# Keys and values of the second, third and fourth batch made in the prologue of the first and kept in DRAM

## The diff under test

For batches 1 to 3 the stages `k`, `v` and `ksplit` are left out. In their place stand stages of the prologue: `ek` (keys) and `ev` (values) on TensorE, ScalarE and GpSimd, `ec` (loads of `ctx`), `es` (stores of keys) and `ew` (stores of values) on the DMA queue of SyncE. They use buffers that the prologue does not need yet (`PT`, `T`, a part of `k_st`, the banks `ps` and `pt`), so the first score, the first maximum and the first evacuation wait for them. ScalarE evacuates each tile of keys twice (whole, and as its high half), GpSimd subtracts, and GpSimd adds the bias of the values. The values of batch 1 go straight into `vas[1]`; those of 2 and 3 go to `v_d` and are read back by a new stage `vin` in the batch before.

```diff
+EARLY = 3
+SHIFTED = ("ctx_loaded", "k_high", "k_low", "k_out", "v_half")
...
+    ("vin",): {"sp": -600},
...
+BEFORE = {
+    ("ec", 3): {"sp": -1604}, ("es", 1): {"sp": -1603}, ("es", 2): {"sp": -1602}, ("ew", 2): {"sp": -1601}, ("es", 3): {"sp": -869}, ("ew", 3): {"sp": -604},
+    ("ek", 1, 0): {"pe": -1910, "act": -1910, "pool": -1914}, ("ek", 1, 1): {"pe": -1898, "act": -1896, "pool": -1910},
+    ("ev", 1, 0): {"pe": -1898, "act": -1896, "pool": -1910}, ("ev", 1, 1): {"pe": -1898, "act": -1896, "pool": -1910},
+    ("ek", 2, 0): {"pe": -1898, "act": -1896, "pool": -1910}, ("ek", 2, 1): {"pe": -1894, "act": -1892, "pool": -1910},
+    ("ev", 2, 0): {"pe": -1894, "act": -1886, "pool": -1910}, ("ev", 2, 1): {"pe": -1894, "act": -1886, "pool": -1910},
+    ("ek", 3, 0): {"pe": -1886, "act": -1876, "pool": -1239}, ("ek", 3, 1): {"pe": -1000, "act": -1500, "pool": -1239},
+    ("ev", 3, 0): {"pe": -949, "act": -1100, "pool": -560}, ("ev", 3, 1): {"pe": -615, "act": -925, "pool": -320},
+}
...
                 if ONCE.get(stage[0], b) != b:
                     continue
+                if stage[0] in ("k", "v", "ksplit") and 1 <= b <= EARLY or stage[0] == "vin" and not 2 <= b <= EARLY:
+                    continue
...
+        todo += [(where[e], 0, stage) for stage, where in BEFORE.items() if e in where]
...
+MADE = [stage for slot in WHEN["pe"] for stage, b in slot if stage[0] in ("ek", "ev")]
...
+        v_d = nc.dram_tensor("v_d", (EARLY + 1, P, C * AH * VW), F32, kind="Internal").ap()
...
+        e_flat = PT[:, :, :, :, :].rearrange("p o h k i -> p (o h k i)")
+        e_ctx = [e_flat[:, i * KE * S:(i + 1) * KE * S].rearrange("p (k s) -> p k s", k=KE) for i in range(2)]
+        e_stage = e_flat[:, 2 * KE * S:2 * KE * S + C * AH * VW]
+        e_pair = T[:, :, :].rearrange("p (o k) s -> p o k s", o=2)
+        e_late = k_st[:, HP // 2:, :].rearrange("p (o k) s -> p o k s", o=2)
+        e_high = [e_pair[:, 0, :, :], e_late[:, 0, :, :].bitcast(F32)]
+        e_low = [e_pair[:, 1, :, :], e_late[:, 1, :, :].bitcast(F32)]
+        e_whole = [[e_pair[:, 1, ct, :] for ct in range(KE)], [OTs[:, :], On[:, :, :, :].rearrange("p o h d -> p (o h d)")]]
+        e_va = [ap.rearrange("p (c h v) -> p c h v", c=C, h=AH) for ap in (vas[1][:, :, :, :].rearrange("p c h v -> p (c h v)"), e_stage)]
...
+        e_banks = ps + pt
...
         def at(name, b, k):
-            return max(b * PER[name] + k, 0)
+            if name in SHIFTED and 1 <= b <= EARLY:
+                return PER[name]
+            return max((b - EARLY * (b > EARLY and name in SHIFTED)) * PER[name] + k, 0)
+
+        def kv_made(b, k):
+
+            return KE * (b - 1) + k + 1
...
+                def early_ctx(b):
+                    sp.dma_start(e_ctx[(b - 1) % 2], t["ctxT"][b * E:(b + 1) * E, :].rearrange("(k p) s -> p k s", p=P)).then_inc(e_ctx_in[(b - 1) % 2], 16)
...
                 load_ctx(0)
+                early_ctx(1)
                 for (dst, src), loaded in kv_loads + more_loads:
                     sp.dma_start(dst, src).then_inc(loaded, 16)
+                early_ctx(2)
...
+                    if k == "ec":
+                        sp.wait_ge(e_full, max(made(("ek", stg[1] - 2, 1)), made(("ev", stg[1] - 2, 1))))
+                        early_ctx(stg[1])
+                    if k == "es":
+                        e = stg[1]
+                        sp.wait_ge(e_read, made(("ek", e, 1)))
+                        sp.wait_ge(e_k_low, kv_made(e, 1))
+                        for hl in range(2):
+                            for kt in range(KE):
+                                sp.dma_start(k_d[e, hl, kt * P:(kt + 1) * P, :], (e_high, e_low)[hl][(e - 1) % 2][:, kt, :]).then_inc(e_k_out[e - 1], 16)
+                    if k == "ew":
+                        sp.wait_ge(e_v_biased, 2 * kv_made(stg[1], 1))
+                        sp.dma_start(v_d[stg[1]], e_stage).then_inc(e_v_out[stg[1] - 2], 16)
+                    if k == "vin":
+                        sp.wait_ge(e_v_out[b - 2], 16)
+                        sp.wait_ge(sems["pv"], at("pv", b - 1, 0))
+                        sp.dma_start(vas[b % 2][:, :, :, :].rearrange("p c h v -> p (c h v)"), v_d[b]).then_inc(e_v_in[b - 2], 16)
                     if k == "kin":
                         g = stg[1]
-                        sp.wait_ge(sems["k_out"], at("k_out", b, 16 * 4))
+                        if 1 <= b <= EARLY:
+                            sp.wait_ge(e_k_out[b - 1], 16 * 4)
+                        else:
+                            sp.wait_ge(sems["k_out"], at("k_out", b, 16 * 4))
+                        if b == 0 and g >= G // 2:
+                            sp.wait_ge(e_k_out[1], 16 * 4)
                         sp.wait_ge(sems["score"], at("score", b, -AH + HG * (g + 1)))
...
+                    if k in ("ek", "ev"):
+                        e, i, n = stg[1], stg[2], made(stg) - 1
+                        src = e_ctx[(e - 1) % 2]
+                        if n == 0:
+                            pe.wait_ge(kv_in, total(kv_in))
+                        pe.wait_ge(e_ctx_in[(e - 1) % 2], 16 * ((e + 1) // 2))
+                        if n >= len(e_banks):
+                            pe.wait_ge(e_read, n + 1 - len(e_banks))
+                        to = e_banks[n % len(e_banks)]
+                        if k == "ek":
+                            for kt in range(KE):
+                                ins = mm(to[:, :], wk[:, kt, i * P:(i + 1) * P], src[:, kt, :], kt == 0, kt == KE - 1)
+                        else:
+                            for c in range(2):
+                                for kt in range(KE):
+                                    ins = mm(to[:, c * E:(c + 1) * E], src[:, kt, (2 * i + c) * P:(2 * i + c + 1) * P], wv[:, kt, :], kt == 0, kt == KE - 1)
+                        ins.then_inc(e_full, 1)
...
+                        pe.wait_ge(e_read, len(MADE))
...
+                    if n == 0 and a == 1:
+                        pe.wait_ge(e_v_biased, 2 * kv_made(1, 1))
+                    elif n == 0 and 2 <= a <= EARLY:
+                        pe.wait_ge(e_v_in[a - 2], 16)
+                    elif n == 0:
...
+                    if k == "ek":
+                        e, ct = stg[1], stg[2]
+                        w, src = (e - 1) % 2, e_banks[(made(stg) - 1) % len(e_banks)]
+                        if made(stg) == 1:
+                            act.wait_ge(kv_in, total(kv_in))
+                        if e > 2 and ct == 0:
+                            act.wait_ge(e_k_out[e - 3], 16 * 4)
+                        act.wait_ge(e_full, made(stg))
+                        act.activation(e_whole[w][ct], src[:, :], ACT.Identity, bias=bk[:, ct:ct + 1]).then_inc(e_k_whole, 1)
+                        act.activation(e_high[w][:, ct, :].bitcast(F32R), src[:, :], ACT.Identity, bias=bk[:, ct:ct + 1]).then_inc(e_read, 1)
+                    if k == "ev":
+                        e, j = stg[1], stg[2]
+                        if e == 1 and j == 0:
+                            act.wait_ge(setup["pool"], 4)
+                        if e == 2 and j == 0:
+                            act.wait_ge(setup["ones"], 1)
+                        if e == 3 and j == 0:
+                            act.wait_ge(e_v_out[0], 16)
+                        act.wait_ge(e_full, made(stg))
+                        act.copy(e_va[min(e, 2) - 1][:, 2 * j:2 * j + 2, :, 0:AD],
+                                 e_banks[(made(stg) - 1) % len(e_banks)][:, :].rearrange("p (c h d) -> p c h d", c=2, d=AD)).then_inc(e_read, 1)
...
+                    if a == 0 and v == 0:
+                        act.wait_ge(e_k_out[0], 16 * 4)
+                        for out in e_v_out:
+                            act.wait_ge(out, 16)
...
+                    if a == 0 and u == 0:
+                        for out in e_k_out:
+                            dve.wait_ge(out, 16 * 4)
+                        for out in e_v_out:
+                            dve.wait_ge(out, 16)
...
+                    if k == "ek":
+                        e, ct = stg[1], stg[2]
+                        w = (e - 1) % 2
+                        pool.wait_ge(e_k_whole, kv_made(e, ct))
+                        pool.wait_ge(e_read, made(stg))
+                        pool.tensor_tensor(e_low[w][:, ct, :].bitcast(F32R), e_whole[w][ct], e_high[w][:, ct, :], ALU.subtract).then_inc(e_k_low, 1)
+                    if k == "ev":
+                        e, j = stg[1], stg[2]
+                        if e == 1 and j == 0:
+                            pool.wait_ge(kv_in, total(kv_in))
+                        pool.wait_ge(e_read, made(stg))
+                        for i in range(2):
+                            v = e_va[min(e, 2) - 1][:, 2 * j + i, :, 0:AD]
+                            pool.tensor_tensor(v, v, bvb[:, :].rearrange("p (h d) -> p h d", d=AD), ALU.add).then_inc(e_v_biased, 1)
```

(17 more changed lines are left out.)

## The computation

```python
Q, K, V = heads(query, Wq, bq), heads(ctx, Wk, bk), heads(ctx, Wv, bv)   # y = x @ W.T + b, 16 heads of 16
scores = Q @ K.T / sqrt(16) + adj
scores = where(mask == 0, -inf, scores)
out = softmax(scores) @ V                                              # then @ Wo.T + bo
```

## Where the time went without the edit

| what | value |
|---|---|
| time, median of 3 runs | 1239.28 us (1235.81 to 1243.9) |
| the profiled execution: its span | 1230.4 us |
| TensorE (PE) busy | 1123.4 us, 91% |
| VectorE (DVE) busy | 1008.8 us, 82% |
| ScalarE (ACT) busy | 780.5 us, 63% |
| GpSimd (POOL) busy | 640.0 us, 52% |

### One profiled run, no edit

The page is one execution under the profiler, slowest core; times in us unless marked ns, Lnnn a source line. Parts: engine busy times, 40 slices in busy tenths (PEclk is TensorE's granted clock), DMA queues, the critical chain, the costliest instruction groups (busy, mean ns, idle before and its releaser), DMA issues. The chain is left out here.

```text
span 1230.4 us, 29926 instructions
## 1 busy us (share of the span) xinstructions
PE 1123.4 (91%) x10292; PEld 833.1 (68%) x10292; DVE 1008.8 (82%) x2536; ACT 780.5 (63%) x1452; POOL 640.0 (52%) x561
## 2 busy tenths in 40 slices
PE   4578999999999999999999999999999999987797
PEld 2346677777777677777777676767877676765554
DVE  5867888888879887888878887888788887878686
ACT  2224776767776677667676676767566676677532
POOL 4563576337832584446742783457542783330376
PEclk9789999999999999999999999999999999999999
DMA  7053105400523024400631034301431033252013
GB/s 213 0 120 83 49 10 143 125 27 27 129 83 91 27 71 95 134 6 27 155 94 54 27 94 100 110 9 59 122 96 52 27 86 77 71 163 95 14 33 139
DMA packets 101812, 96.52 MB, mean 78 GB/s; under 512 B 17341, under 2 KB 76992, under 8 KB 100896
## 3 DMA queue, kind: packets, MB, share of 16 engines
q1 hardware_dynamic: 92912, 76.42, 20.9%
q0 software_dynamic: 6528, 17.57, 6.3%
q10 hardware_dynamic: 2224, 0.62, 0.2%
HBM read 71.49 MB, written 27.26 MB: 80 GB/s over the span
## 5 line engine op out<-in xcount | busy, mean ns | idle before, releaser
L1005 ACT ACTIVATE T<-T,nmx 128x512 f32<-128x512 f32 x512 | 369.3, 724 | 203.0 <-DVE nmx L1411 200.3
L1411 DVE CUSTOM_DVE_ANT_0 T<-ps,am 128x512 f32<-128x512 f32 x512 | 348.2, 685 | 83.2 <-PE ps L557 80.9
L753 PE MATMUL pt<-ident,T 128*128 128x128 f32 x2048 | 310.7, 274 | 19.0 <-ACT PT L967 18.0
L753 PEld LDWEIGHTS pt<-ident,T 128*128 128x128 f32 x2048 | 247.2, 141 | 96.3 <-issue 40.4
L557 PE MATMUL ps<-k_st,q_st 128*128 128x512 f32 x512 | 258.2, 505 | 10.1 <-DMA q_st<-q_d 9.6
L967 ACT COPY PT<-pt 128x512 f32<-128x512 f32 x352 | 201.9, 574 | 16.7 <-PE pt L753 16.6
L1500 POOL TENSOR_TENSOR dmask<-triu,dA 128x1024 fp32r<-128x1024 f32 x64 | 133.2, 2147 | 49.8 <-DVE dA L1207 49.7
L772 PE MATMUL po<-PT,va 128*17 128x128 f32 x4096 | 137.8, 275 | 16.0 <-issue 8.3
L772 PEld LDWEIGHTS po<-PT,va 128*17 128x17 f32 x4096 | 102.5, 97 | 39.5 <-issue 38.2
L1538 POOL TENSOR_TENSOR rr<-se,nhalf 128x1 f32<-128x1 f32 x32 | 21.3, 664 | 204.9 <-DVE se L1293 194.2
L1475 POOL TENSOR_TENSOR xc<-xc,ygT 128x512 f32<-128x512 f32 x90 | 119.0, 1322 | 13.4
(11 more groups left out here) (231 smaller groups left out, 1974.0 us busy)
## 6 DMA issues: line engine op xcount, KB each, us to landing
k_st<-k_d SPq DMA_DIRECT2D x256, 64.0 KB, 2.2
q_st<-q_d SPq DMA_DIRECT2D x256, 64.0 KB, 2.4
am<-in_mask SPq DMA_DIRECT2D x8, 1024.0 KB, 5.5
k_d<-kp SPq DMA_DIRECT2D x32, 256.0 KB, 2.6
am<-in_adj POOLq DMA_DIRECT2D x8, 1024.0 KB, 10.7
q_d<-qp SPq DMA_DIRECT2D x128, 64.0 KB, 1.6
xio<-in_x SPq DMA_DIRECT2D x8, 512.0 KB, 4.5
xio<-in_ctxT SPq DMA_DIRECT2D x8, 512.0 KB, 4.1
```

The lines of the kernel that those rows point to most:

```text
L753: ins = pe.transpose(pt[u % 2][:, kt * P:(kt + 1) * P], T[:, u % RING, kt * P:(kt + 1) * P], ident[:, :])
L1005: act.activation(T[:, u % RING, :], T[:, u % RING, :], ACT.Exp, bias=nmx[:, u % RING:u % RING + 1], scale=-1.0).then_inc(sems["probs"], 1)
L1411: dve.tensor_tensor_reduce(T[:, u % RING, :], ps[(a * UNITS + u) % S_BANKS][:, :], ams[a % 2][:, qt, :], -1.0, 3e38, ALU.add, ALU.min, nmx ...
```

## A guess before measuring

TensorE was taken to set the pace of the steady stretch, with slack in the prologue. From 1239.3 us, 21 us of removed work came off and 7 us of prologue delay went on: 1225 us, between 1213 and 1239.

## Measured

New time over old: 1.0095, so slower.

The kernel after takes 1250.24 us (median of 4 runs, 1247.78 to 1252.49) against 1239.0 us of the kernel before (median of 4 runs, 1235.81 to 1243.9). The ratio is 1.0095, with a 95% interval from 1.0064 to 1.0125: the kernel is 0.95% slower. The profiled execution spans 1246.0 us, against 1230.4 us before.

The account below looks back on a forecast made before the run.

Parts of the forecast that it names:

- TensorE sets the pace of the steady stretch: Steady stretch: TensorE, busy 143.88 of 150 us from 300 to 450 us, is the limit; the other compute engines have slack.
- 22.6 us less work give 21 us: Steady stretch: key and value projections of three batches, 7.5 us each, leave TensorE; nearly all counted as on the path.
- VectorE's relief helps a little: Steady stretch: the bias add and the low halves leave VectorE, a small help with no size given.
- the first score slips by 7 us: Prologue: the first score, at 107.84 us before, comes later; 7 us counted in all for the added work.
- 2 us of overflow: Prologue, GpSimd: 12.3 us of added operations before the first x<-x,dt overflow 10.41 us of idle time by some 2 us.
- 2.7 and 4.1 us: Prologue, GpSimd: two subtractions (2.7 us) before the second chunk's x<-x,dt, four additions (4.1 us) from there to the first score.
- 12.3 us forecast: Prologue, GpSimd: three subtractions and eight additions ahead of the first x<-x,dt take 12.3 us together.
- the added work costs TensorE almost nothing in the prologue: Prologue: TensorE, busy only 17.24 of 31 us, takes the moved projections at almost no cost.
- ScalarE's doubled evacuations: Prologue: evacuating keys twice adds small delays to the in-order chain of convolutions, gates and first queries; no separate size.
- loads of the kept values hide: Steady stretch: loads of the kept values are one early transfer a batch and should hide.
- The way to the other side: Prologue: semaphores and stores delay the first score over 33 us, kernel 1253 us; slower by over 1% had chance 0.05.

## Afterwards

### Why the prediction was wrong

The kernel got 0.95% slower for two reasons. The 22.6 us of TensorE's work that were taken out of the steady stretch (batches 0 to 2, between whose units they had stood) were worth nothing there: with this work left out altogether, and nothing added anywhere, the three batches took 391.2 us against 389.7 us with it, and the kernel 1242.4 us against 1237.0. And GpSimd's share of the work in the prologue (all that runs ahead of the first score) slowed VectorE, which held the first score up: with GpSimd's added operations cut to 16 columns the first maximum came at 113.0 us instead of 121.4, and the kernel took 1244.7 us instead of 1250.2.

- **That TensorE sets the pace of the steady stretch, so that 22.6 us less work give 21 us: wrong, and the step that failed most.** TensorE was busy 96% of the time from 300 to 450 us, but it takes its work in a fixed order, and the projections of keys and values stood where it would have had to wait for VectorE. With them left out and nothing else added, the three batches took 391.2 us instead of 389.7; with them put back as matmuls for nobody, they took 392.5 us instead of the changed kernel's 392.1. In the changed kernel 15.1 us became waits (the longest, 3.27 us, in place of 3.8 us of projections), and the remaining matmuls took 8.5 us more, as 17.0 us of the stretch were at half clock (1.2 instead of 2.4 GHz). The lower clock alone is not what kept the batches long, since with the matmuls for nobody the clock was back at 1.00 and they took as long. The page "TensorE: Matmul & The Clock Gate" of the Trainium skill, section "HAM oscillation — how this bites in real kernels", says that a wait between bursts of matmuls can take the array back to half its rate, so that the next burst starts slow. The trace agrees: the clock was at half from 307.8 us, inside TensorE's wait from 304.98 to 308.25 us. Which chain holds the three batches at some 390 us in TensorE's place is not settled: VectorE was busy for 319.6 of the 392.1 us and waited for scores in its turn.
- **That VectorE's relief helps a little: wrong.** VectorE's busy time in the three batches fell from 331.6 to 319.6 us and the batches did not get shorter. TensorE's longest wait hangs on the longest run of VectorE work between two maxima, 4.1 us here, which the change left alone. With 1.38 us moved out of it that wait fell from 3.27 to 1.99 us, but waits of 1.8 to 2.4 us came up where the work was moved to, and the three batches took 395.7 us.
- **That the first score slips by 7 us: mis-sized, at 12.9 us in the profiled executions** (7.9 and 13.8 us in two others whose prologue has the same stages). The parts named for it, 2 us of overflow, 2.7 and 4.1 us, add up to 8.8 us and not to 7. GpSimd's time ahead of its first `x<-x,dt` (the product of x and dt, its first step in the state-space scan) was summed rightly (12.3 us forecast, 11.8 us measured, from 47.75 to 59.5 us), but only its own queue was asked whether it fits. It did fit: GpSimd idled 5.17 us before that product. What was left out is what its operations do to VectorE's, which took up to 2.2 times as long beside them (0.77 against 0.35 us for a tensor_scalar of 128x256). That is 6.5 us on the chain. The same eleven operations alone, added to the old kernel, put the product back by 6.7 us and the kernel to 1245.0 us against 1237.0; with GpSimd's operations cut to 16 columns in the changed kernel, the product was at 56.4 us again (57.15 in the old kernel, 64.70 in the changed one).
- **That the added work costs TensorE almost nothing in the prologue: right up to that product, open behind it.** With all matmuls in place and GpSimd's operations cut, the product came no later than in the old kernel. From there to the first maximum, though, this kernel took 56.6 us, the changed kernel 56.7 and the old one 51.3, so 2 to 5 us have another cause than GpSimd (another execution of the changed prologue took 53.1 us from there). ScalarE's doubled evacuations, which were counted as small delays, are one candidate: in this part VectorE waited for ScalarE 6.1 us in the old kernel and 9.1 in the changed one. The clock is another: with no early work in its prologue at all a kernel was 3.6 us late at the first maximum, with a stretch at half clock of 10.3 instead of 6.8 us. No run takes the two apart.
- **That loads of the kept values hide: right.** TensorE did not wait for one of them in the batches that read them; the longest waits for a transfer were those for queries, 2.4 us before and 2.0 after.
- **The way to the other side that the prediction named (a first score over 33 us late, through the semaphores) did not come about.** The kernel got slower with a slip of 12.9 us, since the gain that was to pay for it was missing. A range that began from a sure gain of 21 us could not hold 1250 us.
- **Not settled: the batches whose work is unchanged.** From batch 3 to the end the profiled executions before and after agree (732.2 and 732.5 us), but those of four of the five kernels changed for a test took 735.8 to 740.0 us there, for which no trace gives the reason. A difference of a few microseconds between two profiles therefore shows little by itself.

### What to carry to other kernels

When an engine that takes its work in a fixed order is 96% busy, ask of each piece you mean to remove what the engine would do in its place: if the next instruction waits for another engine that is in a long block of its own, the piece is filler, and taking it out may gain nothing, as here. Leaving the piece out tells this in one run before the real change is built. And GpSimd's idle time is not free where VectorE's chain of elementwise operations is the path: ask what VectorE does at that time. Where it waits, or takes maxima of scores, the case gives no sign of a cost: 28 maxima of 128x512 took 0.67 to 0.69 us each in 62.3 us of the steady stretch (242.3 to 304.6 us) in which GpSimd was busy for 28.6 us. No run tried to lay the work there.

### What the runs showed of the hardware

VectorE and GpSimd did not merely slow each other: they fell into one common pace. In the changed kernel three of GpSimd's 128x512 subtractions started at 47.75, 49.42 and 51.10 us, 1.67 us apart, and three of VectorE's scalar_tensor_tensor operations of 128x512 at 48.37, 50.04 and 51.61 us, where one took 0.75 us elsewhere. On 128x256, GpSimd's additions started 0.70 us apart and VectorE's tensor_scalar operations 0.69 us apart, and each of VectorE's took 0.77 us instead of 0.35. The effect came back in the steady stretch: 2.85 instead of 1.38 us for four layer norm operations beside a convolution of GpSimd. The page "SBUF — State Buffer" of the Trainium skill, section "SBUF: two separate sides", tells of a pair of ports that the two share under an exclusive lock, held for a whole instruction; VectorE's operations with two inputs in SBUF, such as this scalar_tensor_tensor, are among those that take it. The trace agrees in that the operations started by turns, one of each engine per period. It does not show how long the lock was held: a period of 1.67 us is less than 2.08 us, the sum of that 0.75 us and the 1.33 us that a 128x512 tensor_tensor of GpSimd took on average in the steady stretch.

TensorE's clock fell to half also behind waits much shorter than 3.27 us, but not behind every one: in the changed kernel a wait of 1.75 us ended at 329.8 us and the clock was at half from 331.7 to 335.1 us, while a wait of the same 1.75 us that ended at 465.0 us was followed by no such stretch. And more matmuls went with a higher clock: with the 22.6 us of matmuls for nobody the clock of the three batches was 1.00 instead of 0.98, and TensorE's idle time 21.9 instead of 34.4 us, in 392.5 against 392.1 us (one profile of each).
